# Perceiver block: quadrant sums in two of four sequences of a tile, key slots turned ahead of query slots

**Trace summary.** How to read it: one execution, slowest core, us unless ns; L and a number is a source line. 1 busy time by engine, 2 the same in 40 slices (tenths; PEclk the granted TensorE clock), 3 DMA queues, 4 the chain that set the end, 5 groups by cost and what they waited for, 6 DMA issues and landing times.

```text
span 1524.5 us, 32958 instructions
## 1 busy us (share of the span) xinstructions
PE 1456.4 (96%) x12566; PEld 1119.0 (73%) x12566; DVE 881.9 (58%) x1909; ACT 730.7 (48%) x1799; POOL 508.1 (33%) x701
## 2 busy tenths in 40 slices
PE   6999998998999999999998998999999999999998
PEld 5877776446877777777775776588868877885887
DVE  5987997489646666666666888442234224323322
ACT  5887777488635555555554887322122212221211
POOL 2444552001026965976657888000000000000000
PEclk9999999999999999999999999999999999999999
DMA  8000000006222163146210000124404421441230
GB/s 309 22 7 3 1 1 22 0 0 181 69 114 77 47 229 107 49 165 234 55 48 2 2 1 2 49 101 154 146 0 151 153 96 49 146 160 47 101 141 14
DMA packets 60520, 124.13 MB, mean 81 GB/s; under 512 B 5008, under 2 KB 15760, under 8 KB 57872
## 3 DMA queue, kind: packets, MB, share of 16 engines
q1 hardware_dynamic: 60432, 122.94, 23.3%
HBM read 108.24 MB, written 14.68 MB: 81 GB/s over the span
## 4 chain that ended last, share of the span: by engine, by line
PE 77%; POOL 9%; DVE 7%; issue 4%; ACT 2%; DMA 1%; DVEq 0%; SPq 0%; POOLq 0%; ACTq 0%
PE ps L997 24%; PE ps L560 18%; PE ps L792 5%; PE ps L566 5%; PE ps L786 4%; PE ps L1048 4%; PE ps L814 3%; POOL R L2091 2%; POOL R L2073 2%; PE ps L802 2%; PE ps L825 2%; PE ps L909 2%; PE ps L764 1%; POOL R L2065 1%; PE ps L661 1%
## 5 line engine op out<-in xcount | busy, mean ns | idle before, releaser
L997 PE MATMUL ps<-R 128*128 128x256 f32 x1792 | 388.6, 380 | 3.4 <-DVE R L1915 3.4
L997 PEld LDWEIGHTS ps<-R 128*128 128x128 f32 x1792 | 340.5, 190 | 51.7 <-issue 6.4
L560 PE MATMUL ps<-R 128*128 128x128 f32 (+1 forms) x1344 | 306.0, 387 | 1.8 <-ACT R L1112 0.9
L560 PEld LDWEIGHTS ps<-R 128*128 128x128 f32 x1344 | 190.6, 195 | 109.7 <-issue 104.7
L2073 POOL TENSOR_TENSOR R<-R,c_inv 128x1024 f32<-128x1024 f32 x64 | 121.0, 1891 | 121.6 <-DVE c_inv L1801 121.6
L1320 ACT ACTIVATE R<-ps,c_nmx 128x257 f32<-128x257 f32 x256 | 118.0, 474 | 60.5 <-DVE c_nmx L1790 60.5
L1765 DVE COPY R<-ps 128x512 f32<-128x512 f32 x128 | 87.8, 686 | 77.2 <-PE ps L814 75.8
L792 PE MATMUL ps<-x_wv,R 128*128 128x256 f32 x512 | 131.3, 380 | 0.0
L2162 POOL TENSOR_SCALAR g_ve<-g_mv 128x4 f32<-128x4 f32 x4 | 0.9, 237 | 332.6 <-DVE g_mv L1864 332.5
L1312 ACT ACTIVATE R<-ps 128x512 f32<-128x512 f32 x64 | 38.2, 597 | 136.5 <-PE ps L792 136.5
L1392 ACT ACTIVATE R<-R,ffn_s 128x256 f32<-128x256 f32 x32 | 16.3, 508 | 167.4 <-DVE R L1922 167.4
(11 more groups left out here) (225 smaller groups left out, 2503.7 us busy)
## 6 DMA issues: line engine op xcount, KB each, us to landing
R<-quadrant_sums SPq DMA_DIRECT2D x32, 1024.0 KB, 6.8
R<-in_f_hq SPq DMA_DIRECT2D x32, 768.0 KB, 4.5
R<-in_ctxT SPq DMA_DIRECT2D x64, 257.0 KB, 2.7
R<-in_f_hq SPq DMA_DIRECT2D x8, 1024.0 KB, 8.8
quadrant_sums<-R SPq DMA_DIRECT2D x8, 1024.0 KB, 8.2
R<-in_ctxT SPq DMA_DIRECT2D x16, 256.0 KB, 3.6
k_ahead<-R SPq DMA_DIRECT2D x16, 256.0 KB, 3.7
R<-k_ahead SPq DMA_DIRECT2D x16, 256.0 KB, 3.1
```

The lines of the kernel that those rows point to most:

```text
L560: r = mm(dst, w[:, ki, fo * P:(fo + 1) * P], src[:, ki, :], start=(ki == 0), stop=(ki == KI - 1))
L997: r = mm(ps[:, 4 * (g % 2) + bk, half * HALF:(half + 1) * HALF], f_wr[g % 3][:, w, ki * P:(ki + 1) * P], src[:, k, ki, :], start=(ki == 0) ...
```

**Starting point.**

| what | value |
|---|---|
| median of 3 runs | 1524.1 us (1523.59 to 1524.49) |
| profiled execution, own time | 1526.27 us |
| profiled execution, span | 1524.5 us |
| mean granted TensorE clock | 0.992 |
| TensorE matmul (PE) busy | 1456.4 us, 96% of the span |
| VectorE (DVE) busy | 881.9 us, 58% |
| ScalarE (ACT) busy | 730.7 us, 48% |
| GpSimd (POOL) busy | 508.1 us, 33% |
| chain that ended last | PE 77%, POOL 9%, DVE 7%, issue 4%, ACT 2%, DMA 1% |

**Computes.**

```python
x = x + _L0_xattn_ref(_layernorm(x), ctx, ctx, ...)   # causal cross-attention
x = x + _L0_attn_ref(_layernorm(x), ...)              # self-attention, gated
x = x + _L0_ffn_ref(_layernorm(x), ...)               # quantised feed-forward
x = x + _L1_xattn_ref(_layernorm(x), ctx, ...)        # cross-attention, 257 keys
x = x + _L1_attn_ref(_layernorm(x), ...)              # self-attention with line bias
x = x + _L1_ffn_ref(_layernorm(x), ...)               # 256 -> 1024 -> 1024 -> 1024 -> 256
...
def _L1_xattn_ref(x1, x2, Wq, bq, Wk, bk, Wv, bv, Wo, bo):
    ...                                               # q, k, v: 16 heads of 16
    scores = jnp.einsum('bhnd,bhmd->bhnm', q, k) * scale
    attn = jax.nn.softmax(scores, axis=-1)
    o = jnp.einsum('bhnm,bhmd->bhnd', attn, v)
    ...
def _L1_attn_ref(x, Wqkv, bqkv, W1p, W2p, plucker_scale, Wout, bout):
    ...
    lines_h = jnp.transpose(plucker_lines(p1, p2), (0, 2, 1, 3))
    Jlines = lines_h @ _J6.T
    plucker_bias = jnp.einsum('bhic,bhjc->bhij', lines_h, Jlines)
    logits = std_logits + plucker_bias * plucker_scale[None, :, None, None]
    ...
def _L1_ffn_ref(x, w1_w, w1_s, w2_w, w2_s, h1_w, h1_s, h2_w, h2_s, w3_w, w3_s):
    h = jax.nn.silu(_tlin(x, w1_w, w1_s)) * _tlin(x, w2_w, w2_s)
    h = jax.nn.gelu(_tlin(h, h1_w, h1_s), approximate=False)
    h = jax.nn.gelu(_tlin(h, h2_w, h2_s), approximate=False)
    return _tlin(h, w3_w, w3_s)
```

**Modification.** Each of the two groups of eight half steps of quadrant sums, before in the sequences 8 to 15 and 28 to 35, goes into the second and third sequence of four tiles each: tiles 2 to 5 and tiles 8 to 11. The loads, stores and two clearings around them move along. In the last self-attention the key slots are turned ahead of the query slots, the semaphore counts both, ScalarE and VectorE copy key blocks after the first count, and ScalarE copies the queries last.

```diff
@@ SyncE, cross-attention
-                    if n == 18:
+                    if n == 24:
                         store_sums(0)
-                    if n == 22:
+                    if n == 28:
                         sp.wait_ge(quad_out, 64)
                         load_quadrants(1)
-                    if n == 38:
+                    if n == 48:
                         store_sums(1)
-                    if n == 44:
+                    if n == 52:
                         sp.wait_ge(quad_out, 128)
                         ...
@@ TensorE, last self-attention
             def p_slots(kind, l, n):
+                pe.wait_ge(s["k_slots"], tile(n - BASE[A1], l))
+                pe.wait_ge(s["v_copied"], tile(n, l))
+                for g in range(G):
+                    r = tr(bank[l][1][:, g * P:(g + 1) * P], ks[l][:, J * g:J * (g + 1), :], ident[:])
+                r.then_inc(s["qk_slots_ready"], 1)
                 pe.wait_ge(s["q_slots"], tile(n - BASE[A1], l))
                 for g in range(G):
                     r = tr(bank[l][0][:, g * P:(g + 1) * P], qs[l][:, J * g:J * (g + 1), :], ident[:])
-                pe.wait_ge(s["k_slots"], tile(n - BASE[A1], l))
-                pe.wait_ge(s["v_copied"], tile(n, l))
-                for g in range(G):
-                    r = tr(bank[l][1][:, g * P:(g + 1) * P], ks[l][:, J * g:J * (g + 1), :], ident[:])
                 r.then_inc(s["qk_slots_ready"], 1)
@@ ScalarE
             def a_keys(kind, l, n):
                 if kind == A1:
-                    act.wait_ge(s["qk_slots_ready"], tile(n - BASE[A1], l))
+                    act.wait_ge(s["qk_slots_ready"], 2 * tile(n - BASE[A1], l) - 1)
                     ...
-                    af(qT1[l], bank[l][0], ACT.Copy)
                     for j in (2, 3):
-                        r = af(key_block(l, j), key_rows(l, j), ACT.Copy)
-                    r.then_inc(s["qT_copied"], 1)
+                        af(key_block(l, j), key_rows(l, j), ACT.Copy)
+                    act.wait_ge(s["qk_slots_ready"], 2 * tile(n - BASE[A1], l))
+                    af(qT1[l], bank[l][0], ACT.Copy).then_inc(s["qT_copied"], 1)
@@ VectorE
             def d_keys(kind, l, i, n):
                 if kind == A1:
-                    dve.wait_ge(s["qk_slots_ready"], tile(n - BASE[A1], l))
+                    dve.wait_ge(s["qk_slots_ready"], 2 * tile(n - BASE[A1], l) - 1)
@@ GpSimd, cross-attention
-                    for m, n0 in enumerate((8, 28)):
-                        if n0 <= n < n0 + 8:
-                            quadrant_sum(m, n - n0)
-                    if n in (48, 52):
-                        p.memset(kbd[(n - 48) // 4], 0.0).then_inc(consts_made, 1)
+                    m, k = divmod(i - 2, 6)
+                    if m < 2 and k < 4 and u in (1, 2):
+                        quadrant_sum(m, 2 * k + u - 1)
+                    if n in (57, 58):
+                        p.memset(kbd[n - 57], 0.0).then_inc(consts_made, 1)
@@ GpSimd, lines_unit
-                p.tensor_copy(qs[l][:, :, HD:HD + NLINE], la[l][:, :, :]).then_inc(s["q_slots"], 1)
                 p.tensor_tensor(ks[l][:, :, HD:HD + NLINE], la[l][:, :, ::-1], plsc[:, :, :], ALU.mult)\
                     .then_inc(s["k_slots"], 1)
+                p.tensor_copy(qs[l][:, :, HD:HD + NLINE], la[l][:, :, :]).then_inc(s["q_slots"], 1)
```

More of the change, by code:

```diff
@@ L607, in p_slots @@
             def p_slots(kind, l, n):
-                pe.wait_ge(s["q_slots"], tile(n - BASE[A1], l))
-                for g in range(G):
-                    r = tr(bank[l][0][:, g * P:(g + 1) * P], qs[l][:, J * g:J * (g + 1), :], ident[:])
                 pe.wait_ge(s["k_slots"], tile(n - BASE[A1], l))
@@ L616, in p_slots @@
                     r = tr(bank[l][1][:, g * P:(g + 1) * P], ks[l][:, J * g:J * (g + 1), :], ident[:])
+                r.then_inc(s["qk_slots_ready"], 1)
+                pe.wait_ge(s["q_slots"], tile(n - BASE[A1], l))
+                for g in range(G):
+                    r = tr(bank[l][0][:, g * P:(g + 1) * P], qs[l][:, J * g:J * (g + 1), :], ident[:])
                 r.then_inc(s["qk_slots_ready"], 1)
```

**Outcome.** Change in run time: -0.45%.

The kernel after takes 1518.2 us, the median of 7 runs (1513.19 to 1520.24), beside 1523.59 us of the kernel before in the same comparison (1521.71 to 1526.48, 7 runs). The ratio is 0.9955, with a 95% interval of 0.9943 to 0.9968: 6.9 us faster by the ratio, between 4.9 and 8.7; the two medians are 5.4 us apart. The profiled execution took 1518.2 us, its span is 1516.4 us at a mean granted clock of 0.993, where the span before was 1524.5 us.

What follows compares the result with a forecast made beforehand. It took GpSimd's work to hold up TensorE in the second cross-attention, and ScalarE's copies in the last self-attention: 1524.1 - 5.5 - 2.0 = 1516.6 us, between 1513.5 and 1521.5.

Steps and rivals of the forecast that it cites:

- What bounds the stretch: Second cross-attention: with a sum in all four sequences GpSimd sets the tile's 25.8 us; TensorE needs about 24.2.
- Its 21.2 us of work: Second cross-attention: taking two sums out of a tile leaves GpSimd 25.8 - 4.6 = 21.2 us, against TensorE's 24.2.
- What is left of the wait: Second cross-attention: 5.5 of 6.4 us of TensorE's waits come back; a little may stay in the third sequence.
- a mean of 6.05 us: TensorE's average per sequence, 24.2 / 4, set against GpSimd's 5.8 us in the third sequence.
- GpSimd's price of a sum: Second cross-attention: each quadrant sum takes GpSimd 2.31 us, read from the chain of waits.
- The slot order: Last self-attention: keys turned first shrink thirteen TensorE waits of 0.38 us, part returning as another wait; 2 us gained.
- The head start: Last self-attention: ScalarE begins key copies some 0.5 us earlier, estimated as four turns at about 0.14 us.
- The 1.2 us ahead of the slot turns: Last self-attention: TensorE's wait for the query slots, 1.2 us, beside 4.9 us for ScalarE's key blocks.
- The strongest way to the other side: Cross-attention waits 9.6 us instead of 6.4, nothing gained in self-attention: 1527.3 us; chance of over 0.2% slower 0.04.

Runs made afterwards that it cites:

- dense sums: Against the kernel with the new sum placement and old slot order: one quadrant sum in each of sequences 8 to 15 and 32 to 39; 1523.5 us, ratio 1.0004 to before.

**Why the prediction was right, and where its terms were off.**

The prediction was 1516.6 us with a range of 1513.5 to 1521.5; measured were 1518.2 us, and a gain of 6.9 us by the ratio (5.4 us between the two medians) where 7.5 were forecast. The main cause of the measured gain is the placement of the quadrant sums: alone, with the old slot order, it measured 5.0 us faster (ratio 0.9967, 0.9955 to 0.9979), and in the profiled executions it takes 6 us out of the second cross-attention, 371.2 against 377.1 us. There TensorE waited four times for GpSimd's normalisation, 6.4 us in all, in the tiles with sums, and none of these waits is left.

- **What bounds the stretch.** The prediction said that with a sum in each of four sequences GpSimd is the clock of a tile, 25.8 us, where TensorE needs about 24.2. The path held: with the sums put back into every sequence, and loads, stores and clearings left in their new places, the kernel took 1523.5 us (ratio 1.0004) and TensorE waited 7.3 us in five waits, just as before. The size of GpSimd's work did not: the operations that the prediction names come to about 24.4 us, and the other 1.4 us of the tile are idle time of GpSimd in front of the fourth normalisation, which it counted as work. Its 21.2 us of work in a tile with two sums are 19.8 by the same count. In the kernel after, a tile of TensorE (from 515.25 to 539.15 us in its chain) takes 23.9 us, so GpSimd's work exceeded that by only 0.5 us a tile, and a wait was 1.6 us. The place within the tile explains the difference: from the fourth normalisation to the first of the next tile it is 4.6 us when nothing waits, and 6.7 us with a sum between them; all four waits came right behind that first normalisation.
- **What is left of the wait.** The prediction expected 5.5 of the 6.4 us back, because in the third sequence bias, sum, shift and normalisation, 5.8 us, stand just under a mean of 6.05 us. This term was 0.5 us too small against the 6.0 us by which the stage shrank. All four waits are gone, and cutting the sums to 8 columns, with their new places kept, made the stage no shorter (371.1 against 371.2 us). The mean over the sequences was the wrong yardstick: in the kernel after, the normalisations of the third and fourth sequence start 8.1 us apart (522.36 and 530.47), with 2.23 us of idle time before the latter, while those of the second and third start 6.15 us apart, with 0.93 us idle. With the sums cut to 8 columns, GpSimd's idle time was 3.10 us in front of the third normalisation and 4.37 us in front of the fourth, but 0.18 and 0.44 us in front of the first and the second. The tight places are these last two, and the change leaves both without a sum.
- **GpSimd's price of a sum.** The chain of waits gave 2.31 us, and the timeline after has 2.33 us between the start of a sum and that of the shift behind it (518.05 and 520.38). The Trainium skill, "Perfetto Trace Analysis", GPSIMD Engine Instruction, advises to time GpSimd by the start-to-start spacing of consecutive instructions and not by the reported duration; here the two agree, 2.33 and 2.37 us. The Trainium skill, "GPSIMD Engine Reference", section 3.1, gives 4497 ns for a two-input fp32 add of 2048 elements; half of it, an estimate of 2.25 us for 1024, is near the 2.36 us measured.
- **The slot order.** The prediction gave it 2 us: keys turned first let ScalarE begin its key copies some 0.5 us earlier, thirteen waits of 0.38 us shrink, and part comes back as another wait. The mechanism held. The thirteen waits, 4.9 us, became three of 2.2 us; with ScalarE put back to its old order and its wait for both sets of slots, and the rest of the change kept, they returned as 5.0 us in thirteen; with VectorE alone made to wait for both sets, they did not. The head start was smaller than forecast: what went away in most rounds is 0.28 us of idle time ahead of ScalarE's first copy, as it is busy until then. What came back is the wait ahead of the turn of the probabilities, 3.5 us beside 2.4 or 3.1 us in traces with the old order. The 1.2 us ahead of the slot turns, which the prediction read as a wait for the query slots, did not shrink; 0.5 us came on top of them. Alone, the new slot order measured 1.4 us (ratio 0.9991, 0.9981 to 1.0001), an interval that just includes no change; the stage went from 174.8 to 173.0 us in the profiled executions. So 2 us is a fair size for the stage, and a little more than the runs as timed showed. Whether turning the keys first is needed, or only the separate count for each of the two sets, was not tested.
- **The clock, which the prediction left out.** The last self-attention took 173.8 to 174.8 us in four traces with the old order, at mean granted clocks of 0.97 to 0.99, so one comparison of two traces can be 1 us off there. The Trainium skill, "TensorE: Matmul & The Clock Gate", HAM oscillation, says that idle gaps of TensorE bring the lower clock. The traces agree in part: in the cross-attention of the kernel after, idle for 2.3 of 371 us, the mean is 1.00; but over the first 18 us of the self-attention it was 0.81, 0.91 or 1.00 with much the same idle time, 3 to 4.5 us.
- **The strongest way to the other side**, sum and bias in the third sequence delaying TensorE by 1.2 us in each of eight tiles, did not happen: no wait for the normalisation is left in these tiles.

The runs of one kernel scatter by more than the slot order is worth: 7 us between the fastest and the slowest of the kernel after (the kernel before had 4.8 us in 7 runs and 6.1 us in 25). Its fastest runs, with spans of 1511.4 and 1512.4 us, had a mean clock of 0.995 and 0.998, its slowest, 1517.9 and 1518.4 us, 0.992 and 0.993. Where such differences can lie shows in the eight traces of the kernels before and after and the six variants. From the start to the first score matmul, where all eight kernels do the same work, the traces took 433.7 to 437.2 us, and the kernels before and after were the two slowest, at 437.2 and 437.0. The stretch of the scores and the one from the last layer's first product to the end repeat within 0.1 us among traces with the same placement of the sums. What makes the first stage differ is open.

**What to carry to other kernels.**

An engine that is busy for a third of the whole span can hold up the bounding engine in one stretch. Add up what it does in one tile there and compare it with the tile time of the bounding engine, but don't stop there: in this kernel the sum over the tile was only 0.5 us too large, and each wait was 1.6 us. Read the gap in front of the side engine's next dependent step in each position of the tile, and put side work only where the gap is longer than the work, over more tiles if need be. When a chain of waits is added up, check that its pieces are all there: a piece of idle time left out looks like work. Where an engine copies two turned operands, give each its own semaphore count, so that the engine can begin when the first is ready.

**What the runs showed of the hardware.**

- The GpSimd operation of 128x1024 fp32 took 1.89 us in the normalisation (a multiply whose second operand is one broadcast value per group of 256 columns) and 2.36 us in the sum (an add or subtract of two full tiles); cut to 8 columns the sum took 0.206 us. Which of the differences between the two makes the 0.47 us was not separated.
- The place of the transfers of quadrants and sums within the cross-attention doesn't show in its length: 377.1 us with dense sums, both with the old places and with the new ones, six to ten sequences later.
